# Splitting the head's weight loads between SyncE's and ScalarE's DMA queues

### What does this kernel compute?

```python
x = x + xattn(layernorm(x), ctx_512, Wq, Wkv_expand, Wout)
x = x + ssm(layernorm(x), nu_log, theta_log, B_re, B_im, C_re, C_im, D)
x = x + ffn(layernorm(x), ...)

def xattn(q, latent_kv, Wq, Wkv_expand, Wout):     # 16 heads, causal
    qp, (k, v) = q @ Wq.T, split(latent_kv @ Wkv_expand.T)
    return softmax(mask(qh @ kh.T / 8)) @ vh @ Wout.T

def ssm(x, ...):                                   # complex diagonal state of 128
    h = A * h + (gamma * B) @ x                    # scan over 32 positions
    return re(C @ h) + D * x

def ffn(x, ...):
    thought = x_norm[:, -1, :] @ agg_w + agg_b
    for _ in range(4):
        t = gelu(layer_norm(thought) @ d1_w + d1_b)
        thought = thought + (t @ d2_w + d2_b)
    out = x + sigmoid(x @ gate_w + gate_b) * (thought @ bc_w + bc_b)
    return layer_norm(out)
```

### What was edited?

ScalarE now issues WkT, parts 1 and 3 of WqT, parts 0 and 2 of WoT and BT at its start, the resident pieces 1, 3, 5 and 7 behind its copy of the Q product, and 9, 11, 13 and 15 behind its copy of the attention output. SyncE issues the rest in the old order. The semaphores, the slots and everything that waits for them are as before.

```diff
             sp.dma_start(x_in, x_rows).then_inc(x_loaded, 16)
             sp.dma_start(ctxT, ctxT_d).then_inc(ctx_in, 16)
-            sp.dma_start(wkT, wkT_d).then_inc(wk_in, 16)
-            for q in range(4):
+            for q in (0, 2):
                 sp.dma_start(wqT[:, q], wqT_d[q]).then_inc(wq_in[q], 16)
             sp.dma_start(wvT, wvT_d).then_inc(wv_in, 16)
-            for q in range(4):
+            for q in (1, 3):
                 sp.dma_start(woT[:, 2 * q:2 * q + 2], woT_d[:, 2 * q:2 * q + 2]).then_inc(wo_in[q], 16)
...
-            sp.dma_start(bT, bT_d).then_inc(b_in, 16)
             sp.dma_start(cT, cT_d).then_inc(c_in, 16)
             sp.wait_ge(q_full, 2)
...
             for r in range(RING_BEHIND):
-                load_resident(r)
+                if r >= R_FREE or r % 2 == 0:
+                    load_resident(r)
             for turn in range(RING):
                 load_through_ring(turn)
...
+            def load_resident(r):
+                act.dma_start(slots(r), ffn_w[resident[r]]).then_inc(res_in[r % IN_FLIGHT], 16)
+
+            act.dma_start(wkT, wkT_d).then_inc(wk_in, 16)
+            for q in (1, 3):
+                act.dma_start(wqT[:, q], wqT_d[q]).then_inc(wq_in[q], 16)
+            for q in (0, 2):
+                act.dma_start(woT[:, 2 * q:2 * q + 2], woT_d[:, 2 * q:2 * q + 2]).then_inc(wo_in[q], 16)
+            act.dma_start(bT, bT_d).then_inc(b_in, 16)
+
             act.wait_ge(xcT_full, 1)
...
             copy(qT[:, 0:4, :], shaped(bank(4), k=4, t=P)).then_inc(qT_ready, 1)
+            for r in range(1, R_FREE // 2, 2):
+                load_resident(r)
...
             copy(oT[:, :, 0:64], shaped(bank(4), k=KD, t=64)).then_inc(oT_ready, 1)
+            for r in range(R_FREE // 2 + 1, R_FREE, 2):
+                load_resident(r)
             act.wait_ge(x1nT_full, 1)
```

### What does the profiler show before the change?

The page is one execution under the profiler, slowest core; times in us unless marked ns, Lnnn a source line. Parts: engine busy times, 40 slices in busy tenths (PEclk is TensorE's granted clock), DMA queues, the critical chain, the costliest instruction groups (busy, mean ns, idle before and its releaser), DMA issues.

```text
span 278.9 us, 5564 instructions; the slowest of 8 cores (275.5 to 278.9 us)
## 1 busy us (share of the span) xinstructions
PE 235.8 (85%) x2486; PEld 120.7 (43%) x2486; DVE 70.4 (25%) x244; ACT 20.1 (7%) x38; POOL 21.8 (8%) x39
## 2 busy tenths in 40 slices
PE   6699856997964858999997766799999999999981
PEld 2699714434622211222242122246863686324650
DVE  4016572015455221010020000242024202401135
ACT  1105030000301000000000000000000000005002
POOL 7000002104200110000000000010001000120000
PEclk9898895989997575988987899998999999999995
DMA  6999999999999999999999999678677877899922
GB/s 190 310 286 332 344 320 355 336 323 355 339 311 333 330 330 314 314 338 330 351 334 320 334 328 331 228 215 233 224 235 242 276 228 233 241 335 318 297 114 75
DMA packets 20518, 80.77 MB, mean 290 GB/s; under 512 B 2680, under 2 KB 2824, under 8 KB 18448
## 3 DMA queue, kind: packets, MB, share of 16 engines
q1 hardware_dynamic: 20204, 80.43, 88.7%
q10 hardware_dynamic: 292, 0.01, 0.1%
HBM read 79.90 MB, written 0.52 MB: 288 GB/s over the span
## 4 chain that ended last, share of the span: by engine, by line
PE 61%; DMA 23%; DVE 9%; SPq 2%; issue 1%; POOL 1%; ACT 1%; DVEq 0%
PE ps L966 18%; DMA mem<-in_ffn_w_dram 16%; PE ps L947 13%; PE ps L848 6%; PE ps L800 6%; PE ps L930 4%; DMA mem<-in_bc_w_dram 4%; DMA mem<-in_WkT_dram 3%; PE ps L905 3%; PE ps L790 2%; SPq L308 2%; PE ps L819 1%; PE ps L862 1%; PE ps L871 1%; PE ps L776 1%
## 5 line engine op out<-in xcount | busy, mean ns | idle before, releaser
L947 PE MATMUL ps<-mem 128*4 128x256 f32 (+1 forms) x1192 | 63.8, 358 | 10.5 <-DMA mem<-in_ffn_w_dram 9.9
L966 PE MATMUL ps<-mem 128*4 128x512 f32 (+1 forms) x512 | 63.6, 622 | 3.6 <-DVE mem L665 2.4
L947 PEld LDWEIGHTS ps<-mem 128*4 128x4 f32 x1192 | 39.6, 87 | 35.2 <-DMA mem<-in_ffn_w_dram 20.1
L966 PEld LDWEIGHTS ps<-mem 128*4 128x4 f32 (+1 forms) x512 | 17.0, 89 | 41.9 <-issue 38.6
L396 POOL TENSOR_TENSOR mem<-mem 128x4 f32<-128x4 f32 (+1 forms) x9 | 7.3, 813 | 198.9 <-DVE mem L652 151.3
L704 DVE STREAM_TRANSPOSE mem<-ps 128x128 f32<-128x128 f32 x12 | 3.8, 314 | 67.7 <-PE ps L947 67.6
L686 DVE STREAM_TRANSPOSE mem<-ps 128x256 f32<-128x256 f32 x16 | 7.2, 449 | 51.6 <-PE ps L966 51.3
L848 PE MATMUL ps<-mem 128*128 128x512 f32 x32 | 16.5, 683 | 0.8 <-DVE mem L600 0.8
L930 PE MATMUL ps<-mem 128*128 128x512 f32 x32 | 16.9, 654 | 0.0
L800 PE MATMUL ps<-mem 128*128 128x128 f32 x128 | 16.4, 298 | 0.0
L800 PEld LDWEIGHTS ps<-mem 128*128 128x128 f32 x128 | 16.3, 214 | 0.0
(11 more groups left out here) (152 smaller groups left out, 143.0 us busy)
## 6 DMA issues: line engine op xcount, KB each, us to landing
mem<-in_ffn_w_dram SPq DMA_DIRECT2D x103, 512.0 KB, 15.9
mem<-in_WqT_dram SPq DMA_DIRECT2D x4, 1024.0 KB, 16.7
mem<-in_WoT_dram SPq DMA_DIRECT2D x4, 1024.0 KB, 28.3
mem<-in_agg_w_dram SPq DMA_DIRECT2D x4, 1024.0 KB, 21.8
mem<-in_gate_w_dram SPq DMA_DIRECT2D x8, 512.0 KB, 12.4
mem<-in_bc_w_dram SPq DMA_DIRECT2D x8, 512.0 KB, 10.0
mem<-in_WkT_dram SPq DMA_DIRECT2D x1, 1024.0 KB, 8.3
mem<-in_WvT_dram SPq DMA_DIRECT2D x1, 1024.0 KB, 22.3
```

Source lines behind the costliest of these rows:

```text
L947: last = nc.tensor.matmul(out[32 * n:32 * n + NB, :], hidT[i][:, at, :], piece_of(step, h)[:, n * W4 + cols.start:n * W4 + cols.stop], sta ...
L966: last = nc.tensor.matmul(hid_bank(step, i)[32 * j:32 * j + through, :], tT[:, k, 0:through], piece_of(step, h)[:, j % 2 * H4:(j % 2 + 1) ...
```

### How long did it take before?

| | |
|---|---|
| median of 3 runs | 280.49 us (280.45 to 294.69) |
| profiled execution, span of the slowest core (core 6) | 278.9 us |
| spans of the 8 cores | 275.5 to 278.9 us |
| TensorE busy | 235.8 us, 85% |
| VectorE busy | 70.4 us, 25% |
| ScalarE busy | 20.1 us, 7% |
| moved by the DMA engines | 80.77 MB, mean 290 GB/s |
| share of 16 engines' span, queue q1 | 88.7% |
| chain that ended last | TensorE 61%, DMA 23%, VectorE 9% |

### What was predicted before the run?

The prediction took TensorE's wait for WkT and its K and Q products, and nearly full DMA engines, as the limits, with bytes setting the first feed-forward pass's end. Sum: 280.5 - 0.6 = 279.9 us, range 276.5 to 282.5 us.

### Did it help?

Slower: a run takes 8.2% more time than it did.

The changed kernel took 304.38 us (median of 4 runs, 303.78 to 313.12) against 280.72 us for the kernel before. The ratio is 1.082, with a 95% interval of 1.0765 to 1.0874: 8% slower. In some executions the cores of one die or of both ran at a lower granted TensorE clock and took longer, whichever the kernel; the ratio leaves those out. Its profiled execution took 303.78 us, with a span of 301.7 us on core 1.

The account below looks back on a forecast made before the run.

Parts of the forecast that it names:

- the head's delay: At the start, before the scores: K and Q products move with WkT, expected between 1 us earlier and 2 us later.
- the change removes no byte: All loads: the change moves as many bytes as before and only lets two queues draw on engines already full.
- bytes set the end of the first feed-forward pass: First feed-forward pass, last ffn_w wait ending at 175.66 us: bytes moved set its end, not the queue they were issued on.
- WkT lands between 1 us earlier and 2 us later: Start of the kernel: WkT, at 9.96 us before, is issued sooner but shares bandwidth with x, ctxT and WqT's first quarter.
- the resident pieces which ScalarE issues find a backlog: ScalarE's issues at about 32 and 46 us: queues still hold work, so the DMA engines do not run dry.
- up to 2 us of a later TensorE is taken up by the 35 us of waits for `ffn_w`: First feed-forward pass: its ffn_w waits of 15.74 and 19.13 us take up to 2 us of later K and Q products.
- a fuller start gives 0.6 us: First 3.5 us, at four tenths: the idle six tenths are 2.1 us of traffic, of which 0.6 us was counted as gain.
- The strongest way to the other side: Over 62 us with work in both queues, interleaved reads cut the rate 3%, delaying step 0 by 2 us, to 282.5 us.

### Why was the prediction wrong?

The prediction was 279.9 us and no change; 304.38 us was measured. The main cause: four small loads that the diff doesn't touch, the parameters `nu_log`, `theta_log` and D of the state-space block, stayed on ScalarE's queue, now behind 6 MB of weights. `theta_log`, 512 bytes, landed at 44.65 us; in the kernel before it had been used from 20.57 us on. VectorE and ScalarE use it, in program order, ahead of their copies of Q, so the scores began 23.8 us later (56.52 us for 32.73). With only those four loads issued first and every other part of the change kept, the kernel took 1.013 of the kernel before (1.0079 to 1.0186) in place of 1.082. With only those four loads put behind the head weights in the kernel before, and no large load moved, it took 311.48 us where that kernel took 288.0.

The step that failed is the head's delay. The prediction let the head move with WkT, the weight of the K product, alone, by at most 2 us, and put the delay of the small loads on ScalarE's queue at nothing, without a reason; the runs showed 23.8 us in its place. Step by step:

- That the change removes no byte, and that bytes set the end of the first feed-forward pass. The first is right: 80.78 MB against 80.77 MB, and in the full stretch of 140 to 176 us 335 GB/s against 330. But bytes set the end only while the engines have something to move.
- That WkT lands between 1 us earlier and 2 us later. Right: at 10.0 us both times. What I hadn't counted is the other party of the sharing: x landed at 9.8 us in place of 4.3 and VectorE's first work with it, so the K product began at 13.92 us and not at 10.10. It came to little: with the small loads behind WkT, x as late and the K product at 13.94 us, the cores whose mean granted clock was at least 0.895 took 278.15 us against 278.3.
- That the resident pieces which ScalarE issues find a backlog, so that the DMA engines do not run dry. This failed with the head. I priced the queues by the large loads alone and took the times of the rest of the head as given. The engines stood idle for 24.7 us between 57 and 140 us, because SyncE waited 18.0 us for the Wout product to free slots, 18.2 us for the sum behind the state-space block, which opens the ring of four slots for the streamed weights, and 18.0 us for TensorE's use of the first piece in that ring. It isn't ScalarE's pieces that did it: with them back on SyncE, and the small loads still behind the head weights, the kernel took 1.085 of the kernel before, and the DMA share of 95 to 115 us was 0.22.
- That up to 2 us of a later TensorE is taken up by the 35 us of waits for `ffn_w`. The bound of 2 us was harmless; the reading behind it wasn't. The 35 us are legs of the chain, in which TensorE works on pieces as they land; its own idle time in that pass was 10.7 us, and no more than that can take up a late TensorE. Of the 26.1 us by which the first pass began late (131.72 us for 105.64), 3.1 us were taken up and 22.95 us came through.
- That a fuller start gives 0.6 us. It didn't come: the first 3.5 us moved 76 GB/s against 148.
- The strongest way to the other side was a 3% loss of rate by the interleaving of two queues. No run shows such a loss: the mean over the first 57 us was 309 GB/s before and after. The delay of a load already on ScalarE's queue is in neither the sum nor the rivals, though ScalarE's timeline of the kernel before shows that load, and the engine idle for 7.3 us until it landed.

Two things are left open. The slowest core's clock was lower in the changed kernel (0.868 against 0.892 in the profiled executions), and at a granted clock of 0.895 or more the loss was 6.0%, not 8.2%; in the first 57 us, where TensorE was busy for 28.6 us in place of 46.2, the granted clock was 0.75 against 0.86, but no run tells how much of the lower clock comes from the change. And with the small loads issued early, the whole-kernel time still lay above the kernel before (291.67 us where that took 288.0, 288.24 where it took 282.62), while the cores at 0.895 or more showed no difference in the second of these (278.15 us against 278.3). No run separates a real cost of the split from the lower clock.

### What carries over to other kernels?

Before large loads are put on another engine's queue, list the small loads already on it and when their readers are due: large loads put ahead of them delay their landing, here from 12.7 to 31.0 us after their issue with 6 MB ahead. Find the readers in program order, too: a wait in an engine that runs in order holds up everything behind it, wanted or not. And a pass that waits for loads is a cushion for a late stage ahead of it only by the engine's own idle time in that pass (10.7 us here, where the chain showed 35), and less if the loads' slots are freed by that stage.

### What did the runs show of the hardware?

- Two loads of 512 bytes, issued one behind the other with nothing large ahead of them on their queue, took 8.6 and 12.7 us from issue to landing while the other queue kept the 16 engines full. The second of them took 5.8 us when it was issued in the first 2 us, 13.9 us behind 1 MB, and 31.0 us behind 6 MB; issued by SyncE at 21.2 us as the last behind 12.7 MB, a part of which had landed by then, it took 25.4 us. These times fit a cost made of what is left of its own queue and of what the other queue moves meanwhile; no run takes the two apart.
- Two loads issued at the same time on two queues slow each other: x (512 KB) took 3.6 and 4.6 us in two kernels with WkT 0.9 us behind it on the same queue, 8.3 to 9.0 us in four kernels with WkT issued at the same moment on ScalarE's, and 4.6 us with WkT issued 1.8 us later there; that WkT then took 14.0 us. The Trainium skill, "DMA: Bandwidth & Descriptors", section "Issuing engines are not separate DMA queues", says that issuing on several engines saves only the sequencer's time for the issue. The runs agree: the mean over 57 us was 309 GB/s before and after.
